# Moving the last FFN2 group of a block into the next block's work, and V ahead of Q in the last projection step

**Profiler page.** How to read it: one execution, slowest core, us unless ns; L and a number is a source line. 1 busy time by engine, 2 the same in 40 slices (tenths; PEclk the granted TensorE clock), 3 DMA queues, 4 the chain that set the end, 5 groups by cost and what they waited for, 6 DMA issues and landing times.

```text
span 2879.6 us, 54701 instructions; the slowest of 8 cores (2857.8 to 2879.6 us)
## 1 busy us (share of the span) xinstructions
PE 2784.2 (97%) x21672; PEld 1128.2 (39%) x21672; DVE 1047.0 (36%) x1340; ACT 2313.7 (80%) x2237; POOL 717.4 (25%) x917
## 2 busy tenths in 40 slices
PE   6999999999999999999999999999999999999998
PEld 2444333333443334333433344334433344334343
DVE  2423333243225332442234323533243234433352
ACT  3321999989998999989988999899989999899610
POOL 0000000222222322331233123222233222412354
PEclk9999999999999999999999999999999999999999
DMA  9725998434564356533762456345643465246537
GB/s 283 258 95 151 142 168 159 144 116 139 165 226 136 137 170 215 196 115 122 229 215 102 138 175 227 123 144 190 230 150 129 131 219 205 104 145 214 165 106 238
DMA packets 119211, 483.35 MB, mean 168 GB/s; under 512 B 18096, under 2 KB 37680, under 8 KB 99120
## 3 DMA queue, kind: packets, MB, share of 16 engines
q0 software_dynamic: 67600, 240.21, 28.9%
q1 hardware_dynamic: 51360, 239.64, 24.5%
HBM read 453.60 MB, written 61.87 MB: 179 GB/s over the span
## 4 chain that ended last, share of the span: by engine, by line
PE 86%; DVE 5%; issue 4%; DMA 3%; ACT 1%; SPq 1%; POOL 0%; DVEq 0%; ACTq 0%; POOLq 0%
PE ps_od L392 34%; PE pf L332 16%; PE ps_s L363 15%; PE pf L331 10%; PE ps_od L390 3%; PE ps_s L274 3%; PE pf L289 2%; PE ps_od L289 2%; ACT es_sb L597 1%; DVE dd_sb L736 1%; DMA h_sb<-x 1%; SPq L873 1%; DVE h_sb L792 1%; DVE st_sb L752 1%; DMA w_sb<-w_scr 1%
## 5 line engine op out<-in xcount | busy, mean ns | idle before, releaser
L597 ACT ACTIVATE es_sb<-ps_s 128x1024 bf16<-128x1024 f32 x2048 | 2081.7, 1024 | 227.9 <-PE ps_s L363 118.4
L392 PE MATMUL ps_od<-es_sb,v_sb 64*128 64x512 bf16 x7016 | 1808.5, 378 | 3.6 <-DMA v_sb<-v_scr 3.6
L392 PEld LDWEIGHTS ps_od<-es_sb,v_sb 64*128 64x128 bf16 x7016 | 596.7, 94 | 654.8 <-PE ps_od L392 280.0
L363 PE MATMUL ps_s<-q_sb,k_sb 64*128 64x512 bf16 x4096 | 783.7, 380 | 36.4 <-ACT es_sb L597 30.5
L999 POOL DMA_DIRECT2D w_sb<-w_scr x768 | 417.1, 544 | 1337.5 <-PE pf L332 1042.4
L332 PE MATMUL pf<-w_sb,hT_sb 64*128 64x512 bf16 x2832 | 726.5, 377 | 0.0
L332 PE MATMUL pf<-h1T_sb,w_sb 64*128 64x512 bf16 x2520 | 649.6, 378 | 0.0
L817 DVE TENSOR_SCALAR hT_sb<-pf,b_pp 128x512 bf16<-128x512 f32 x256 | 190.1, 742 | 538.7 <-PE pf L332 437.2
L363 PEld LDWEIGHTS ps_s<-q_sb,k_sb 64*128 64x128 bf16 x4096 | 201.1, 94 | 368.0 <-issue 91.6
L332 PEld LDWEIGHTS pf<-w_sb,hT_sb 64*128 64x128 bf16 x2832 | 262.3, 94 | 142.2 <-issue 1.0
L726 DVE COPY raw_sb<-ps_od 128x512 f32<-128x512 f32 x64 | 44.3, 692 | 728.4 <-PE ps_od L390 728.4
(11 more groups left out here) (72 smaller groups left out, 1555.0 us busy)
## 6 DMA issues: line engine op xcount, KB each, us to landing
w_sb<-w_scr POOLq DMA_DIRECT2D x768, 256.0 KB, 4.2
v_sb<-v_scr SPq DMA_DIRECT2D x64, 1536.0 KB, 8.8
k_sb<-k_scr SPq DMA_DIRECT2D x56, 1024.0 KB, 11.9
xst<-xt SPq DMA_DIRECT2D x16, 1024.0 KB, 12.3
w_scr<-w POOLq DMA_DIRECT2D x32, 512.0 KB, 12.2
h_sb<-x SPq DMA_DIRECT2D x32, 512.0 KB, 17.8
y<-h_sb SPq DMA_DIRECT2D x32, 512.0 KB, 4.0
v_scr<-vst POOLq DMA_DIRECT2D x8, 1536.0 KB, 7.6
```

The lines of the kernel that those rows point to most:

```text
L363: m = e.matmul(ps_s[g % 2][:, hh * 512:(hh + 1) * 512], k_sb[p % 2][hh * 64:(hh + 1) * 64, kc * 128:(kc + 1) * 128], q_sb[hh * 64:(hh + 1) ...
L392: m = e.matmul(ps_od[hh][:], vals, probs, start=(kc == 0 and part == "lo"), stop=(kc == 31 and part == "hi"), tile_position=(r.start, 0))
L597: e.activation(es_sb[g % NES][:], ps_s[g % 2][:], AF.Exp, scale=SCALE,).wait_op(pe_s, g + 1, "sem-ge").then_inc(act_exp, 1)
```

**Starting point.**

- median of 3 runs: 2887.84 us (2883.52 to 3103.39)
- profiled execution: 2881.16 us
- span of its slowest core: 2879.6 us (cores 2857.8 to 2879.6)
- TensorE matmul busy: 2784.2 us (97%)
- ScalarE busy: 2313.7 us (80%)
- VectorE busy: 1047.0 us (36%)
- GpSimd busy: 717.4 us (25%)
- chain that ended last: TensorE 86%, VectorE 5%, issue 4%, DMA 3%

**Computes.**

```python
pattern = einsum('bhid,bhjd->bhij', k, q) * scale
prob = softmax(pattern, axis=-2)
out = einsum('bhis,bhid->bhsd', prob, v)
x = layernorm(x + concat(out) @ Wo + bo)
h = gelu(x @ w1 + b1)
x = layernorm(x + h @ w2 + b2)
```

**Modification.** Of the four FFN2 groups of a block, the last (token tiles 2 and 3, second half of the columns) leaves the end of the block's own 128 steps and runs in the next block's, between Wo and the transposes. The second layer norm of tiles 2 and 3 and their store go with it, into the next block's FFN1. For the last block the group stays at the end. The quotas change: one empty step a block instead of three, a second burst of 28 units instead of 36. In the first block's post work, the 16 steps of the place are left without filler. Layer norm statistics get a buffer of their own for each of the two norms. In the first stage, the last step projects V before Q, and Q's last store goes behind V's.

```diff
-U_T, U_F1, U_F2, U_END = 64, 80, 336, 592
-QUOTA = [4] * 16 + [0, 0] + [4] * 4 + [0] + [4] * 48 + [64, 4, 4, 36] + [4] * 53
-L_GELU = (71, 74)
+U_D, U_T, U_F1, U_F2, U_END = 64, 128, 144, 400, 592
+QUOTA = [4] * 36 + [0] + [4] * 48 + [64, 4, 4, 28] + [4] * 39
+L_GELU = (85, 88)
...
+    if J < 256 + START and U_D < CUM[l] <= U_T:
+        return False
     return QUOTA[l] == 4 and not U_T < CUM[l] <= U_F1
...
+def f2_place(pq, q4):
+
+    if q4 < 3:
+        return pq, U_F2 + 64 * q4, G_F2 + 2 * q4
+    if pq < NQ - 1:
+        return pq + 1, U_D, G_D
+    return pq, U_END, NG
...
         def pe_stage_a(e):
             for st in range(NQ):
                 wait_chunk(e, "x", st, 0)
                 wait_chunk(e, "x", st, 1)
...
+                if st < NQ - 1:
+                    pe_q_block(e, st)
+                pe_v_block(e, st)
+
+            pe_q_block(e, NQ - 1)
...
         def pe_post(e, pq, which):
...
+            if pq:
+                k = yield from pe_f2(e, pq - 1, 3, which, k)
             for tt in range(4):
                 gi = G_T + tt
...
-            for q4 in range(4):
...
+            for q4 in range(3):
+                k = yield from pe_f2(e, pq, q4, which, k)
+            if pq == NQ - 1:
+                yield from pe_f2(e, pq, 3, which, k)
...
         def act_post(e, pq):
             l = 0
             for tp in range(2):
-                while l < due(32 * (tp + 1)) + 2:
+                while l < due(32 * (tp + 1)) + 4:
                     yield
                     l += 1
                 act_rstd(e, pq, 0, tp)
+            if pq:
+                while l < due(U_T) + 4:
+                    yield
+                    l += 1
+                act_rstd(e, pq - 1, 1, 1)
...
         def dve_post(e, pq):
...
-                if tt == 2:
-                    dve_apply(e, pq, 0, 0)
+            for tt in range(2):
+                while l < due(U_D) + 2 + tt:
                     yield
                     l += 1
-                    dve_apply(e, pq, 0, 1)
+                dve_apply(e, pq, 0, tt)
+            if pq:
+                nst, l = yield from dve_f2(e, pq - 1, 3, nst, l)
...
+                if pq and hc in (1, 2):
+                    dve_apply(e, pq - 1, 1, hc + 1)
...
         def gp_stage_a(e):
             e.dma_start(idb[:], id_d).then_inc(ld_id, 16)
             for st in range(NQ):
-                if st:
...
+                if 1 <= st < NQ - 1:
+                    gp_store_q(e, st)
                 e.wait_ge(dve_v, 8 * (st + 1))
...
+            gp_store_q(e, NQ - 1)
...
         def gp_post(e, pq):
...
                 for tt in range(4):
-                    if l == (21, 24, 33, 36)[tt]:
+                    if l == (19, 22, 36, 39)[tt]:
                         gp_residual(e, pq, tt)
```

More of the change, by code:

```diff
@@ L36 @@
 NG = 52
-G_T, G_F1, G_F2 = 8, 12, 44
+G_D, G_T, G_F1, G_F2 = 8, 10, 14, 46
 CUM = [sum(QUOTA[:i + 1]) for i in range(len(QUOTA))]
@@ L45, in due @@
 def due(u):
-    return next(i for i, c in enumerate(CUM) if c >= u)
+    return next((i for i, c in enumerate(CUM) if c >= u), len(QUOTA))
 def slot(u):
@@ L64, in split, with group, f2_group, rs_index @@
     l = (J - START) % 128
+    if J < 256 + START and U_D < CUM[l] <= U_T:
+        return False
     return QUOTA[l] == 4 and not U_T < CUM[l] <= U_F1
-def group_base(pq):
-    return KG + NG * pq
+def group(pq, gi):
+    return KG + NG * pq + gi - (2 if pq or gi >= G_D else 0)
+def f2_place(pq, q4):
[4 more added lines that the diff above has]
+    return pq, U_END, NG
+def f2_group(pq, q4, ab):
+    b, _, gi = f2_place(pq, q4)
+    return group(b, gi + ab)
+def rs_index(pq, which, tp):
+    if which == 0:
+        return 4 * pq + tp - (1 if pq else 0)
+    return 4 * pq + 2 if tp == 0 else min(4 * pq + 5, 4 * NQ - 1)
 def f2_order():
@@ L89, in fill_bank @@
     u = CUM[l - 1] + i
+    if u < U_D:
+        return (u // 8) % 2
     if u < U_T:
-        return (u // 8) % 2
+        return F2_SEQ[u - U_D][0]
     if u < U_F2:
@@ L198, in build @@
         xmean_b = SB("xmean_b", [128, 8], BF16)
-        st_sb = SB("st_sb", [128, 4 * 12], F32)
+        st_sb = SB("st_sb", [128, 8 * 12], F32)
         mv_sb = SB("mv_sb", [128, 8 * 2], F32)
@@ L260, in wait_chunk, with pe_q_block, pe_v_block @@
             e.wait_ge((act_cast, dve_cast)[i % 2], i // 2 + 1)
+        def pe_q_block(e, st):
+            for fc in range(8):
+                n = st * 8 + fc
+                if st == 0 and fc % 2 == 0:
+                    wait_chunk(e, "q", 0, fc // 2)
+                if n >= 4:
+                    e.wait_ge(act_q, n - 3)
+                for cc in range(8):
+                    m = e.matmul(qbank[n % 4],
+                                 wq_sb[:, cc * E + fc * 128: cc * E + (fc + 1) * 128],
+                                 xT[:, (st * 8 + cc) * 512:(st * 8 + cc + 1) * 512],
+                                 start=(cc == 0), stop=(cc == 7))
+                m.then_inc(pe_q, 1)
+        def pe_v_block(e, st):
+            for half in range(2):
+                for j in range(4):
+                    n = st * 8 + half * 4 + j
+                    if st == 0 and j == 0:
+                        wait_chunk(e, "v", 0, 2 * half)
+                        wait_chunk(e, "v", 0, 2 * half + 1)
+                    if n >= 4:
+                        e.wait_ge(dve_v, n - 3)
+                    for cc in range(8):
+                        x0 = (st * 8 + cc) * 512 + j * 128
+                        m = e.matmul(vbank[n % 4][:], xT[:, x0:x0 + 128],
+                                     wv_sb[:, cc * E + half * 512: cc * E + (half + 1) * 512],
+                                     start=(cc == 0), stop=(cc == 7))
+                    m.then_inc(pe_v, 1)
         def pe_stage_a(e):
@@ L412, in pe_f2_waits @@
                 if hc == 0:
-                    pe_bank(e, group_base(pq) + G_F2 + 2 * q4 + ab)
+                    pe_bank(e, f2_group(pq, q4, ab))
                 if ab == 0 and hc % 2 == 0:
@@ L417, in pe_f2_waits, with pe_f2 @@
                     e.wait_ge(act_gelu, 2 * pq + 1 + hc // 24)
+        def pe_f2(e, pq, q4, which, k):
+            b, u0, g0 = f2_place(pq, q4)
+            tp = q4 // 2
+            for i, (ab, hc) in enumerate(F2_SEQ):
+                u = u0 + i + 1
+                part = pe_part(128 * (b + 1) + START + due(u), which)
+                while k < 5 * due(u):
+                    yield
+                    k += 1
+                if part in ("hi", "all") and i % 4 == 0:
+                    pe_f2_waits(e, pq, q4, i)
+                while k < slot(u):
+                    yield
+                    k += 1
+                if part is None:
+                    continue
+                n = NWB * pq + NHC + q4 * 16 + hc // 2
+                t0 = hc * 512 + (2 * tp + ab) * 128
+                m = pe_mm(e, pf[ab][:], hT_sb[:, t0:t0 + 128],
+                          w_sb[n % NW][:, (hc % 2) * 512:(hc % 2 + 1) * 512],
+                          part, hc == 0, hc == NHC - 1)
+                if part != "hi":
+                    if hc == NHC - 1:
+                        m.then_inc(pe_fill, 1)
+                    elif ab == 1 and hc % 2 == 1:
+                        m.then_inc(pe_w2, 1)
+            return k
         def pe_post(e, pq, which):
-            base = group_base(pq)
             k = 0
@@ L432, in pe_post @@
                         if part in ("hi", "all") and cc == 0:
-                            pe_bank(e, base + gi)
+                            pe_bank(e, group(pq, gi))
                             if gi == 0:
@@ L473, in pe_post @@
                     if part in ("hi", "all") and cc == 0:
-                        pe_bank(e, base + gi)
+                        pe_bank(e, group(pq, gi))
                         e.wait_ge(ld_w[n % NW], 16 * (n // NW + 1))
                         if hc == 0:
-                            e.wait_ge(dve_fill, base + G_F1)
+                            e.wait_ge(dve_fill, group(pq, G_F1))
                     while k < slot(u):
@@ L600, in act_rstd @@
         def act_rstd(e, pq, which, tp):
-            n = 4 * pq + 2 * which + tp
+            n = rs_index(pq, which, tp)
             c = which * 4 + tp * 2
@@ L621, in act_post @@
                 l += 1
-            e.wait_ge(dve_fill, base + G_F1 + 24)
+            e.wait_ge(dve_fill, group(pq, G_F1 + 24))
             e.activation(hT_sb[:, 0:24 * 512], hT_sb[:, 0:24 * 512], AF.Gelu).then_inc(act_gelu, 1)
@@ L626, in act_post @@
                 l += 1
-            e.wait_ge(dve_fill, base + G_F1 + 32)
+            e.wait_ge(dve_fill, group(pq, G_F1 + 32))
             e.activation(hT_sb[:, 24 * 512:], hT_sb[:, 24 * 512:], AF.Gelu).then_inc(act_gelu, 1)
[L629 to L633, removed]
+            while l < due(U_F2 + 128) + 2:
+                yield
+                l += 1
+            act_rstd(e, pq, 1, 0)
+            if pq == NQ - 1:
+                act_rstd(e, pq, 1, 1)
         def act_program(e):
```

(116 more changed lines are left out.)

**After the run.** About level: a run takes 0.46% less time than it did.

The changed kernel takes 2873.32 us (median of 7 runs) against 2885.57 us (7 runs of the kernel before beside it): a ratio of 0.9954, 95% interval 0.9942 to 0.9966, so 12 us or 0.5% faster. Two of the seven executions before, of 3066.17 and 3103.39 us, were slow ones, and the ratio leaves them out. The profiled execution took 2868.86 us, its slowest core 2867.3 us, and the mean span of the eight cores fell from 2871.0 to 2857.2 us.

What follows compares the result with a forecast made beforehand. The prediction took TensorE to bound most of the span, ScalarE close behind; -8 - 1.6 + 4 - 3 gave about -9 us, from 2888 to 2879 us. It predicted 2878 us, 8 times in 10 between 2862 and 2892.

Steps and rivals of the forecast that it cites:

- its four terms: Steady blocks -8 us, first block -1.6 us, tail +4 us, first stage -3 us; together about -9 us.
- the first stage's: End of the first stage: V's last store starts some 14 us earlier, so its reload is in time; -3 us.
- The way to slower that it named: After Wo, crowded loads, residual and VectorE work cost TensorE some 3 us in seven blocks; tail hides nothing; near 2910 us.
- a steady block -1.1 us: Seven steady blocks: two empty steps filled, +0.2 us; second GELU burst smaller, -1.75 us at most; together -8 us.
- the forecast's own term: Steady blocks: fewer empty steps and a second GELU burst of 28 matmuls instead of 36; -1.1 us a block.
- -1.6 us for 16 empty ones: First block: 16 steps where a last FFN2 group would run stay unfilled, each -0.1 us.
- The step that failed: Attention: ScalarE's 2.05 us per step scaled by exponentials completed, giving 2.22 us for a filled step, 2.12 us without filler.
- +4 us forecast: Tail: the preceding block's group adds 14 us, less a covered layer norm wait and 3 us of VectorE work.
- The 64 matmuls at 14 us: Tail: the last block's post also runs the preceding block's FFN2 group, adding 14 us.
- The two reliefs: Tail: the group covers TensorE's 6.8 us idle ahead of the transposes, and VectorE loses 3 us of layer norm work.
- The wait ahead of the transposes, priced at 6.8 us: Tail: TensorE's idle time of 6.8 us in 2740 to 2760, waiting for layer norm, would be covered by the moved group.
- The 3 us for VectorE's lighter load: Tail: second layer norm work of the preceding block leaves VectorE's way, estimated at 3 us.

**Why the forecast sum came near and its terms did not.**

The forecast was -9 us, from 2888 to 2879; measured were -12 us. Sign and size are right, but the sum came near by luck: of its four terms only the first stage's was near its value, and the two large errors, in the blocks and in the tail, cancel. The way to slower that it named, waits of some 3 us in each block behind Wo, came at about half that size (1.7 us).

**Main cause of the gain: a wait in each block, that the forecast didn't have.** The forecast gave a steady block -1.1 us, all from fewer empty steps and a smaller GELU burst. Measured were -3.2 us (307.15 to 303.99). In the kernel before, VectorE is late with the sums of Wo's last tile, because the normalization of a head pair falls into the same steps. ScalarE's logarithm for the layer norm stood between two exponentials and waited 2.44 us for the variance, TensorE idled 2.62 us for want of a free score buffer, and in 42 of 48 blocks its granted clock then went to 1.2 GHz for 3.4 us or longer. Moving that one ScalarE instruction two steps later, with nothing else changed, took a block from 307.15 to 303.55 us, without a single fall, and the kernel to a ratio of 0.9895 (0.9826 to 0.9964). The new quota alone left the block at 307.07 us; the old quota in the changed kernel cost 0.84 us a block, so the forecast's own term was near its size. The gain per block is that of the wait and the clock behind it, and only a quarter that of the quota.

**What in the change removed the wait.** The change has ScalarE's later place too, but doesn't need it: with that instruction put back two steps in the changed kernel, a block still took 304.1 us. The change also puts VectorE's first two normalizations of finished tiles behind Wo's last sums instead of between them, and it starts the moved group right behind Wo, where TensorE waits 1.7 us for VectorE's sum. By the traces, the first of these two is enough: counted from the start of step 14 of a block, the variance is ready after 9.0 us instead of 12.0 (median of 40 blocks), and with the instruction put back it came 2.5 us before it was needed, of which TensorE's wait accounts for 1.9. That is worked out from traces; no run had one of the two without the other. What runs show is that TensorE's wait of 2.6 us became one of 1.7 us, usually without a fall of the clock (4 of 48).

**The price of the lower clock can be read from the traces.** Of the 40 blocks 1 to 5 of the kernel before, the four without a fall took 305.6 to 306.0 us, those with 3.4 us at 1.2 GHz mostly 306.9 to 307.5, one with 6.8 us 308.4. So a fall of 3.4 us cost about 1.5 us; TensorE had been idle just before it, but the four without a fall show that the same idle time doesn't always bring one.

**First block: a step without filler was priced too high.** The forecast took 2.12 us for an empty step and 2.22 for a filled one, and -1.6 us for 16 empty ones. Measured: empty steps take 1.86 us, filled ones mostly 2.16 to 2.20, and the first block 297.1 us (median of cores; the mean of 299.7 has three cores that wait up to 5.8 us for weights near its end) where a steady one takes 304.0: -6.9 us. About 5 us of that are the 16 steps; the other 2 are the wait at the moved group, which the first block doesn't have. The step that failed divided ScalarE's busy time by 1024 ns an exponential, but exponentials overlap; the counts in the rows that it used (22 exponentials in 20 us, 37 in 40) would have given 1.82 and 2.16 us. Ten of them in steps without filler, as the timeline of the kernel before has them:

```profile
553.20 9.37 ACT L597 ACTIVATE es_sb<-ps_s 128x1024 bf16<-128x1024 f32 x10
```

The last one taken whole, that is 0.93 us from start to start ((9.37 - 1.02) / 9). The Trainium skill, in "ScalarE: Activation LUTs", section "What ACT_TABLE_LOAD costs", says that back-to-back activations overlap by about 93 ns. This trace agrees: 1024 - 928 = 96 ns.

**Tail: +4 us forecast, +17.4 measured (165.3 to 182.7).** The 64 matmuls at 14 us were right where no load is late: with GpSimd's residual spread out, the stretch from Wo's end to the transposes took 13.7 us more than before; in the changed kernel it took 18.1 more. The two reliefs set against them did not come. The wait ahead of the transposes, priced at 6.8 us, was to be covered by the moved group; but of 5.9 us that TensorE idled there, 4.7 were left. The 3 us for VectorE's lighter load were an estimate without a row, and no run shows them: Wo starts 11.7 us after the last step's start in both kernels, and from FFN1's start to the end the tail takes 127.9 us instead of 127.3. Groups of instructions of TensorE, before and after:

```profile
L461 PE MATMUL pf<-idb,h1b_sb 128*128 128x128 bf16 x32 | 3.2, 262 | 5.9 <-DVE h1b_sb L767 4.3 <-DVE h_sb L792 1.6
```

```profile
L368 PE MATMUL pf<-w_sb,hT_sb 128*128 128x512 bf16 x64 | 16.0, 411 | 4.0 <-DMA w_sb<-w_scr 3.8 <-DVE h_sb L861 0.3
L528 PE MATMUL pf<-idb,h1b_sb 128*128 128x128 bf16 x32 | 2.8, 240 | 4.7 <-DVE h1b_sb L814 3.5 <-DVE h_sb L838 1.2
```

The normalized tiles have two buffers, so tiles 2 and 3 are made only after the transposes of 0 and 1, however early the statistics are; and VectorE now has the moved group's sums to do in between. And the group brought a wait of its own, 3.8 us for weights (first row after), because its loads stand behind GpSimd's residual. From the chain that ended last in the kernel after (start us, us, what):

```profile
2716.60 3.79 POOL h_sb L1091
...
2722.81 3.65 DMA w_sb<-w_scr
2726.47 0.14 issue
2726.60 4.16 PE pf L368 x12
```

With the residual of the last block spread out over FFN1 the tail fell to 177.3 us; bunched at FFN1's start it rose to 187.1, as FFN1's loads then came late. In attention a step takes 2.2 us and uses one weight tile of the moved group, and there TensorE waits for none of that group's loads; in the tail four matmuls of 0.21 us use one.

**First stage: -3 us forecast; with Q ahead of V put back, steps 0 to 132 grew by 3.4 us on the mean.** The mechanism held: V's reload was waited for (3.6 us on the slowest core before), and with V first it isn't. The forecast saw one wait, but there are two: in step 33 two cores of the kernel before also waited for a later reload of V, core 4 for 9.9 us. Together TensorE waited 4.3 us for V on the mean of the cores before, and not at all after. The stretch fell by 6.0 us between the two kernels, and the four executions with Q first have 291.6 to 294.2 us where the five with V first all have 288.2. Why the second reload is in time too stays open.

**What the group's move itself is worth.** Step by step, for a block: ScalarE's later instruction -3.60 (307.15 to 303.55), the rest of the change at the old quota +1.28 (to 304.83), the new quota -0.84 (to 303.99). In the first block the move gives 6.7 us (303.8 us with the later instruction alone, 297.1 in the changed kernel), less than it costs in the tail (17.4 us). So the one later instruction alone, with mean core spans of 2840.3 to 2848.7 us in four executions, is ahead of the whole change, with 2855.1 to 2864.6 us in seven.

**What to carry to other kernels.**

Before a schedule is rebuilt to cover a wait, look for the instruction that does the waiting: here ScalarE, stopped for a small operand (2.4 us for a variance), stopped TensorE behind it, and moving that one instruction by two steps was worth more than moving 64 matmuls. Price a step by the distance between starts, not by busy time over the mean of an instruction. Work that hides beside attention gets its inputs at attention's pace; moved into the tail it needed a weight tile every 0.86 us instead of every 2.2, and loads that one engine issues between its elementwise work must then be looked at afresh. And a sum that comes out near says little about its terms: check each against the stretch that it was for.

**What was not expected of the hardware.**

The granted clock fell in 42 of 48 blocks of the kernel before, always at the same place: TensorE had idled 2.6 us, and the lower level then held for 3.4 or 6.8 us, which cost 1.5 us or about 3. The fall thus added more than half to the wait that came ahead of it. In the other six blocks it did not fall in this place. In the tail of the kernel after, the clock falls again behind the 3.8 us that TensorE waited for weights: the moved group's matmuls had a mean of 411 ns at a granted clock of 0.92, where the last five of Wo's had 379 ns.
